# Graph attention with exact-split matmuls on one core: the first keys' copies and halves moved ahead, and SyncE's stores and x loads moved to the start of a period

## The chip, the cores and the metric

One core of one Trainium2 chip. The time is the device time of the kernel in microseconds (us). The core has TensorE (PE; its weight loads are PEld), VectorE (DVE), ScalarE (ACT), GpSimd (POOL) and SyncE (SP). The rows SPq and ACTq are the DMA issues of SyncE and ScalarE.

## The reference

```python
def reference(x, adj, Wq, bq, Wk, bk, Wv, bv):   # x 4096x256, adj 4096x4096
    h = jnp.maximum(_layernorm(x, axis=-1), 0.0)
    q, k, v = h @ Wq.T + bq, h @ Wk.T + bk, h @ Wv.T + bv
    a = q @ k.T / sqrt(256) + adj + adj
    return x + softmax(a, axis=-1) @ v
```

All in float32. The scores are 4096 x 4096, the values 4096 x 256.

## The kernel before, in words

**Arithmetic.** The query and key weights are multiplied into one matrix, so that a score is h times (M h). Every factor of a matmul is split into a high and a low half in fp16, and a product is three matmuls (high by high, high by low, low by high). Scores of two tiles of 128 rows by 1024 keys are made from seven such products instead of eight (a Strassen scheme: the operands T1 to T4 of the keys and S1 to S4 of the queries are sums of the blocks B11, B21, B22 and A11 to A22).

**Start.** x comes in eight groups of 512 rows (`load_x`). For each, VectorE makes the statistics (`statistics`, lines 1041 to 1056), GpSimd the factors (`layernorm_factors`), ScalarE normalises (`normalise`, line 709), TensorE transposes (`transpose_h`, line 1457), ScalarE copies the transpose to SBUF (`copy_h`, line 722), GpSimd makes the key sums (`key_sum_t1` to `t4`, lines 556 to 580), and the operands get a high half (`high_key`, ScalarE, line 735) and a low half (`low_key`, VectorE, line 1064, or GpSimd, line 616). The folded weights get theirs at lines 827 to 832 (ScalarE) and 1256 to 1274 (VectorE). From these TensorE projects the values (`project_v`) and the query side g (`project_g`); g is stored to DRAM (`store_g`) and later read back for one pair of tiles (`load_g`, line 400). Each engine's order in the start is written out by hand, call by call.

**Periods.** Then a loop over n, the period: 64 periods of scores, four for a pair of tiles p = n // 4 (one for each 1024 keys). Every engine has a function `period(n)` that says in which order it works. In period n TensorE makes the seven products of n and weighs (`weigh`, softmax weights times values, line 1443) the unit n - 7 in four pieces; VectorE adds the adjacency (lines 1079 to 1094) and takes the maximum (line 1101), and turns the exponentials of unit u = n - 4 in blocks of 32 (`turn`, line 1128). SyncE and ScalarE then move each half of the turned unit by eight small DMAs into one of three buffers xT (`exchange_a`, line 420, by SyncE; `exchange_b`, line 789, by ScalarE). ScalarE makes the high half of a piece (`high`, line 807) and GpSimd the low half (`low`, line 625). A buffer xT is free when GpSimd is done with the unit three before (`arrival_free`, wait on `split_lo`).

Once per pair: SyncE reads the query side of the next pair (`load_g`, at n % 4 == 0), GpSimd makes the query sums (`query_sums`, lines 592 to 595, at the end of a period with n % 4 == 1), ScalarE the high half (`high_query`, lines 762 and 763, at n % 4 == 2) and GpSimd the low half (`query_low`, line 602, same period). SyncE loads one tile of x for each of the two tiles (`load_xy`, line 379) into a ring of six slots; ScalarE normalises it a second time for the row bias (`h_for_bias`, line 812, at n % 4 == 1 and 2), GpSimd adds bv, VectorE writes the output into the same slot (`finish`, line 1191), and SyncE stores it (`store`, line 385). `refill` (line 372 by way of `load_rows`) loads the next 512 KB of adjacency rows once the exchange of the unit that held them has landed.

A load into a slot waits until the tile that was in it is stored:

```python
            def load_xy(t):
                slot = t % XY
                wait(sp, stored[slot], 16 * (t // XY))
                sp.dma_start(xy[:, slot, :], x_rows[:, t, :]).then_inc(xy_loaded[slot], 16)
```

With XY = 6, tile 2p waits for the store of tile 2p - 6 = 2(p - 3). That store is issued at n % 4 == 3 of the pair p - 1, as the last thing of the period.

All waits stand in the instruction streams: an engine that waits holds up everything behind it in its own order, and for SyncE these are all its later DMA issues.

Of the kernel before, what the change touches and what calls it, by code (L numbers as in the profile page):

```python
# [18 lines left out]
PAIRS = TILES // 2  # L19
# [3 lines left out]
QUADS = 4  # L23
# [25 lines left out]
B11, B21, B22, T3, T1, T2, T4 = range(7)  # L49
# [20 lines left out]
def attention_kernel(nc, x, adj, wq, bq, wk, bk, wv, bv, out):  # L70
# [4 lines left out]
    with ctx:  # L75
# [215 lines left out]
        def unit_in_range(u):  # L291

            return 0 <= u < PERIODS
# [67 lines left out]
        def _(sp):  # L361
# [14 lines left out]
# [5 lines that stand above are left out]
            def store(t):  # L381
                slot = t % XY
                sp.wait_ge(y_done, t + 1)
                count = P // 2 if t >= TILES - 2 else P
                sp.dma_start(out[t * P:t * P + count, :], xy[0:count, slot, :]
                             ).then_inc(stored[slot], 16)
# [26 lines left out]
            def exchange_a(u):  # L413

                sp.wait_ge(turned, 2 * u + 1)
                arrival_free(sp, u)
                row = unit_row(u, 0)
                for k in range(2):
                    for i in range(P // Q):
                        sp.dma_start(arrivals(u)[k * Q:(k + 1) * Q, i].rearrange("p j q -> p (j q)"),  # L420
                                     row[i * Q:(i + 1) * Q, k * CH:(k + 1) * CH]).then_inc(landing(u, 0), 16)
# [77 lines left out]

            def period(n):  # L500
                p, u = n // QUADS, n - EXP_LAG
                if unit_in_range(u - 1):
                    refill(u - 1, 0)
                if n % QUADS == 0 and p + 1 < PAIRS:
                    load_g(p + 1)
                if unit_in_range(u):
                    exchange_a(u)
                if unit_in_range(u - 1):
                    refill(u - 1, 1)
                if n % QUADS == 3 and p >= 2:  # L510
                    store(2 * (p - 2))
                if n % QUADS == 0 and p >= 3:
                    store(2 * (p - 3) + 1)
                if n % QUADS in (0, 1) and 2 <= p < PAIRS:
                    load_xy(2 * p + n % QUADS)

            for n in range(SETUP, PERIODS + WEIGH_LAG + 2):
                period(n)
# [185 lines left out]
        def _(act):  # L704
            def normalise(g, k):
                slot, t = g % len(X_UNITS), g * KT + k
                act.wait_ge(ln_done, g + 1)
                act.wait_ge(x_loaded[slot], 16 * (g // len(X_UNITS) + 1))
                nc.scalar.activation(x_ring[slot][:, k, :], x_ring[slot][:, k, :], ACT.Relu,
                                     scale=ln_all[:, 0, t:t + 1], bias=ln_all[:, 1, t:t + 1]  # L710
                                     ).then_inc(h_done, 1)

            def copy_h(g, c):
                q = g // 2
                if q == 1:
                    act.wait_ge(small_done, 1)
                if q >= 2:

                    low_keys(act, q - 2, B11, B21, B22)
                    act.wait_ge(t_made, 4 * (q - 1))  # L720
                act.wait_ge(h_transposed, DC * g + c + 1)
                nc.scalar.copy(hf[q % 2][g % 2][:, c], hT_ps[c][:]).then_inc(hf_done, 1)

            def high_key(q, i):

                if i in (B11, B21):
                    act.wait_ge(hf_done, 4 * q + i + 1)
                    source = hf[q % 2][0][:, i]
                elif i == B22:
                    act.wait_ge(hf_done, 4 * q + 4)  # L730
                    source = hf[q % 2][1][:, 1]
                else:
                    act.wait_ge(t_made, key_sums(q, i))
                    source = tf[:, i - T3]
                nc.scalar.copy(top[:, i, q, 0], source).then_inc(top_hi, 1)
# [83 lines left out]
            normalise(0, 3)  # L819
            normalise(1, 0)  # L820
            normalise(1, 1)
            normalise(1, 2)
            normalise(1, 3)
            copy_h(0, 0)
            copy_h(0, 1)
            act.wait_ge(scales_done, 1)
            nc.scalar.activation(m_hi[:], m_ps, ACT.Copy, scale=m_scale[:]).then_inc(weights_hi, 1)
            nc.scalar.activation(fold[:, 0], m_ps[:, 1, :], ACT.Copy, scale=m_scale[:]
# [3 lines left out]
            nc.scalar.activation(fold[:, 1], wvT_ps[:, 1, :], ACT.Copy, scale=wv_scale[:]  # L832
                                 ).then_inc(weights_hi, 1)
            copy_h(1, 0)
            high_key(0, B11)
            high_key(0, B21)
            copy_h(1, 1)
            high_key(0, T1)
            high_key(0, B22)
# [160 lines left out]
            u = PERIODS - EXP_LAG  # L1000
# [31 lines left out]
        def _(dve):  # L1032
# [179 lines left out]
            for c in range(DC):  # L1212
# [39 lines left out]
            link(nc.vector.tensor_scalar(inv_omega[:], power[:, 1:2], 1.0 / V_TOP, None, ALU.mult))  # L1252
            nc.vector.tensor_scalar(g_bias[:], small_ps[:, D:D + DC], kappa[:], None, ALU.mult
                                    ).then_inc(scales_done, 1)
            dve.wait_ge(weights_hi, 2)
            nc.vector.scalar_tensor_tensor(m_lo[:].rearrange("p c d -> p (c d)"), bank[1][:],
                                           m_scale[:], m_hi[:].rearrange("p c d -> p (c d)"),
                                           ALU.mult, ALU.subtract).then_inc(weights_lo, 1)
            low_key(0, B11)
            dve.wait_ge(weights_hi, 4)  # L1260
            nc.vector.scalar_tensor_tensor(wv_lo[:].rearrange("p c d -> p (c d)"), bank[0][:],
                                           wv_scale[:], wv_hi[:].rearrange("p c d -> p (c d)"),
# [3 lines left out]
            nc.vector.scalar_tensor_tensor(fold[:, 3], wvT_ps[:, 0, :], wv_scale[:], fold[:, 1],  # L1266
                                           ALU.mult, ALU.add).then_inc(folded, 1)
            statistics(2)
            low_key(0, B21)
            dve.wait_ge(weights_hi, 6)  # L1270
            dve.wait_ge(folded, 2)
            nc.vector.tensor_tensor(ms_lo[:], fold[:, 2], ms_hi[:], ALU.subtract
# [477 lines left out]
```

## Time and profile before

| | us |
|---|---|
| median of 3 runs | 727.5 |
| lowest, highest | 726.57, 727.71 |
| the profiled execution, its own time | 730.97 |
| span of the profiled execution | 729.2 |
| TensorE busy | 691.5 |
| VectorE busy | 598.0 |
| ScalarE busy | 433.7 |
| GpSimd busy | 432.0 |
| mean granted TensorE clock | 0.988 |

The span is what the trace shows, from the first to the last instruction; the execution's own time is 1.8 us longer. The four engines run side by side, so their busy times don't add up to the span. In the rows, a bracket such as [1.84 <-POOL wT L625] at the end is the idle time of that engine just before the row and what ended it.

### The profile page before, as it was taken

To read this page: it belongs to the slowest core of one execution; us is meant where nothing else is said; L and a number is where in the kernel's file an instruction comes from. 1 tells how busy PE (TensorE), PEld (TensorE's weight loads), DVE (VectorE), ACT (ScalarE), POOL (GpSimd) and SP (SyncE) were. 2 spreads that over 40 slices of the span, in tenths; PEclk is the share of its full clock that TensorE was granted. 3 is DMA by queue.
4 is the path that set the end of the run, shared out by engine and by line. 5 is a ranking of instruction groups with operands and counts; after the bars stand their busy time and mean duration, and the time that the engine had idled before them with its cause. 6 is when DMAs were issued, how large, how long until landed. Compare 5 with 4: busy or idle time off the path is not lost.

```text
span 729.2 us, 14700 instructions
## 1 busy us (share of the span) xinstructions
PE 691.5 (95%) x4799; PEld 472.2 (65%) x4799; DVE 598.0 (82%) x1282; ACT 433.7 (59%) x732; POOL 432.0 (59%) x436
## 2 busy tenths in 40 slices
PE   4589999899989899999999999999999999999988
PEld 4455554566757576666666666666666676666766
DVE  4889877879777788888797878797887978887996
ACT  3799663566565566574665656656656565656530
POOL 1789603556565656565565657565646566564667
PEclk7799999999999999999999999999999999999999
DMA  7298588898979899998989898989889898987473
GB/s 263 104 285 224 141 232 232 239 242 228 245 183 235 220 259 223 246 238 212 243 232 241 221 251 202 266 225 256 227 227 247 234 234 240 243 223 196 111 190 77
DMA packets 93244, 161.06 MB, mean 221 GB/s; under 512 B 20976, under 2 KB 41840, under 8 KB 93168
## 3 DMA queue, kind: packets, MB, share of 16 engines
q1 hardware_dynamic: 68432, 126.41, 65.7%
q10 hardware_dynamic: 24736, 33.72, 18.7%
q8 instruction: 38, 0.62, 0.4%
q14 instruction: 38, 0.31, 0.2%
HBM read 80.35 MB, written 8.39 MB: 122 GB/s over the span
## 4 chain that ended last, share of the span: by engine, by line
PE 64%; DVE 9%; DMA 8%; issue 6%; POOL 4%; ACTq 3%; SPq 3%; ACT 3%; DVEq 0%; POOLq 0%
PE bank L1443 35%; PE bank L1504 28%; DMA xT<-rows 4%; ACTq L789 3%; DMA xy<-in_x 3%; SPq L420 2%; POOL wT L625 2%; DVE rows L1128 1%; DVE stats L1046 1%; DVE rows L1101 1%; ACT wT L807 1%; DMA rows<-in_x 1%; DVE top L1137 1%; POOL a_op L602 1%; DVE row_max L1162 1%
## 5 line engine op out<-in xcount | busy, mean ns | idle before, releaser
L625 POOL TENSOR_TENSOR wT<-xT,wT 128x512 f16<-128x512 f32 x233 | 268.8, 1165 | 219.3 <-ACT wT L807 217.7
L1443 PE MATMUL bank<-v_sb,wT 128*128 128x256 f16 x2796 | 344.0, 273 | 7.2 <-POOL wT L625 4.2
L1504 PE MATMUL bank<-top,a_op 128*128 128x512 f16 x1344 | 330.8, 379 | 4.5 <-DVE chunk_max L1101 2.3
L1443 PEld LDWEIGHTS bank<-v_sb,wT 128*128 128x128 f16 x2796 | 272.4, 98 | 91.0 <-POOL wT L625 6.3
L1504 PEld LDWEIGHTS bank<-top,a_op 128*128 128x128 f16 x1344 | 130.8, 98 | 114.5 <-DVE chunk_max L1101 3.6
L778 ACT ACTIVATE rows<-rows,exp_bias,exp_scale 128x1024 f32<-128x1024 f32 x128 | 158.7, 1240 | 58.1 <-issue 31.3
L807 ACT CAST wT<-xT 128x512 f16<-128x512 f32 x233 | 137.3, 609 | 87.2 <-PE bank L1443 42.1
L1101 DVE CUSTOM_DVE_ANT_0 rows<-bank,rows 128x512 f32<-128x512 f32 x256 | 173.5, 680 | 10.7 <-PE bank L1504 2.3
L1128 DVE STREAM_TRANSPOSE rows<-rows 128x1024 f32<-128x1024 f32 x128 | 158.3, 1239 | 9.9 <-ACT rows L778 9.7
L1086 DVE SCALAR_TENSOR_TENSOR rows<-rows,adj_scale,bank 128x512 f32<-128x512 f32 x64 | 47.7, 745 | 48.0 <-PE bank L1504 48.0
L1079 DVE SCALAR_TENSOR_TENSOR rows<-rows,adj_scale,bank 128x512 f32<-128x512 f32 x64 | 47.6, 744 | 20.2 <-PE bank L1504 19.3
L769 ACT ACTIVATE rows<-rows,adj_scale 128x512 f32<-128x512 f32 x64 | 46.2, 722 | 25.5 <-issue 17.3
L1094 DVE SCALAR_TENSOR_TENSOR rows<-rows,adj_scale,bank 128x512 f32<-128x512 f32 x64 | 47.2, 737 | 12.7 <-PE bank L1504 12.7
L812 ACT ACTIVATE h_tile<-xy,ln_all 128x256 f32<-128x256 f32 x32 | 19.1, 600 | 61.1 <-DMA xy<-in_x 61.1
L602 POOL TENSOR_TENSOR a_op<-g_pair,a_op 128x512 f16<-128x512 f32 x15 | 17.6, 1174 | 37.2 <-ACT a_op L763 37.2
L1443 PE MATMUL bank<-v_sb,top 128*128 128x256 f16 x276 | 31.5, 273 | 2.2 <-DVE top L1137 1.3
L1443 PEld LDWEIGHTS bank<-v_sb,top 128*128 128x128 f16 x276 | 25.6, 98 | 7.9 <-POOL top L625 1.9
L1443 PE MATMUL bank<-xT,top 128*128 128x256 f16 x144 | 21.0, 285 | 10.1 <-DVE top L1064 6.9
L1443 PEld LDWEIGHTS bank<-xT,top 128*128 128x128 f16 x144 | 14.2, 102 | 15.6 <-DVE top L1064 7.0
L778 ACT ACTIVATION_READ_ACCUMULATOR rows<-rows,exp_bias,exp_scale 128x1 f32 x128 | 23.9, 187 | 0.0
L1142 DVE CUSTOM_DVE_ANT_0 h_tile<-h_tile,wqbk_row,rbias 128x256 f32<-128x256 f32 x32 | 23.3, 729 | 0.1
L632 POOL TENSOR_TENSOR xy<-xy,bv_row 128x256 f32<-128x256 f32 x32 | 23.2, 729 | 0.0
(115 smaller groups left out, 463.0 us busy)
## 6 DMA issues: line engine op xcount, KB each, us to landing
rows<-in_adj SPq DMA_DIRECT2D x128, 512.0 KB, 5.8
xT<-rows SPq DMA_DIRECT2D x488, 64.0 KB, 3.6
xT<-rows ACTq DMA_DIRECT2D x488, 64.0 KB, 4.1
rows<-in_x SPq DMA_DIRECT2D x8, 512.0 KB, 6.2
xy<-in_x SPq DMA_DIRECT2D x32, 128.0 KB, 5.7
g_scratch<-xT SPq DMA_DIRECT2D x16, 256.0 KB, 3.3
g_pair<-g_scratch SPq DMA_DIRECT2D x15, 256.0 KB, 7.2
out_y<-xy SPq DMA_DIRECT2D x30, 128.0 KB, 5.1
```

The costliest lines, as they stand in the source:

```text
L602: nc.gpsimd.tensor_tensor(a_op[:, p % 2, 1, 0:4].rearrange("p (t c) q -> p c t q", t=2), g_pair[:], a_op[:, p % 2, 0, 0:4].rearrange("p (t ...
L625: nc.gpsimd.tensor_tensor(split_piece(m, 1), exchanged(m), split_piece(m, 0), ALU.subtract).then_inc(split_lo, 1)
L769: nc.scalar.activation(part, part, ACT.Copy, scale=adj_scale[:]).then_inc(adj_scaled, 1)
L778: nc.scalar.activation(row, row, ACT.Exp, scale=exp_scale[:], bias=exp_bias[:, p % 2, t:t + 1], accum_out=unit_sum(u, part)).then_inc(expe ...
L807: nc.scalar.copy(split_piece(m, 0), exchanged(m)).then_inc(split_hi, 1)
L1079: nc.vector.scalar_tensor_tensor(part, part, adj_scale[:], t_ps[n % 2][:], ALU.mult, ALU.add).then_inc(t_read[n % 2], 1)
L1086: nc.vector.scalar_tensor_tensor(part, part, adj_scale[:], t_ps[n % 2][:], ALU.mult, ALU.add).then_inc(t_read[n % 2], 1)
L1094: nc.vector.scalar_tensor_tensor(part, part, adj_scale[:], t_ps[n % 2][:], ALU.mult, ALU.add).then_inc(t_read[n % 2], 1)
L1101: return nc.vector.tensor_tensor_reduce(out=row, in0=ps[:], in1=row, scale=1.0, scalar=-3.0e38, op0=ALU.add, op1=ALU.max, accum_out=chunk_ ...
L1128: nc.vector.transpose(unit_row(u, part), unit_row(u, part)).then_inc(turned, 1)
L1443: return nc.tensor.matmul(out_ap, stationary, moving, start=first, stop=last)
L1504: last = nc.tensor.matmul(ps[:], s, mv, start=first and k == 0, stop=k == 2, skip_group_check=True)
```

## The change

It has two parts, and nothing in them changes what is computed.

In the start, ScalarE copies the first group's transpose and casts the high halves of the first two key operands (B11, B21) between the normalisations (1, 1) and (1, 2), ahead of the weights; VectorE makes their low halves ahead of the weights' low halves. In the periods, SyncE does the odd tile's store and the x load first, then exchange_a, then the first refill and load_g, then the second refill; the even tile's store stays at the end.

```diff
             def period(n):
                 p, u = n // QUADS, n - EXP_LAG
+                if n % QUADS == 0 and p >= 3:
+                    store(2 * (p - 3) + 1)
+                if n % QUADS in (0, 1) and 2 <= p < PAIRS:
+                    load_xy(2 * p + n % QUADS)
+                if unit_in_range(u):
+                    exchange_a(u)
                 if unit_in_range(u - 1):
                     refill(u - 1, 0)
                 if n % QUADS == 0 and p + 1 < PAIRS:
                     load_g(p + 1)
-                if unit_in_range(u):
-                    exchange_a(u)
                 if unit_in_range(u - 1):
                     refill(u - 1, 1)
                 if n % QUADS == 3 and p >= 2:
                     store(2 * (p - 2))
-                if n % QUADS == 0 and p >= 3:
-                    store(2 * (p - 3) + 1)
-                if n % QUADS in (0, 1) and 2 <= p < PAIRS:
-                    load_xy(2 * p + n % QUADS)
...
             normalise(1, 1)
+            copy_h(0, 0)
+            high_key(0, B11)
+            copy_h(0, 1)
+            high_key(0, B21)
             normalise(1, 2)
             normalise(1, 3)
-            copy_h(0, 0)
-            copy_h(0, 1)
             act.wait_ge(scales_done, 1)
...
             copy_h(1, 0)
-            high_key(0, B11)
-            high_key(0, B21)
             copy_h(1, 1)
...
+            low_key(0, B11)
+            low_key(0, B21)
             dve.wait_ge(weights_hi, 2)
...
-            low_key(0, B11)
             dve.wait_ge(weights_hi, 4)
...
             statistics(2)
-            low_key(0, B21)
             dve.wait_ge(weights_hi, 6)
```

**SyncE, one group of four periods in the middle of the kernel.** xT<-rows are the exchanges, rows<-in_adj the adjacency rows, g_pair the query side of the next pair, out_y the stores, xy<-in_x the tiles of x. Before, the group that begins at n % 4 == 0 behind a store:

```order
L385 DMA out_y<-xy 128x256
L372 DMA rows<-in_adj 128x1024
L400 DMA g_pair<-g_scratch 128x512
L420 DMA xT<-rows 32x512 x8
L372 DMA rows<-in_adj 128x1024
L385 DMA out_y<-xy 128x256
L379 DMA xy<-in_x 128x256
L372 DMA rows<-in_adj 128x1024
L420 DMA xT<-rows 32x512 x8
L372 DMA rows<-in_adj 128x1024
L379 DMA xy<-in_x 128x256
```

The same stretch with the change:

```order
L385 DMA out_y<-xy 128x256 x2
L379 DMA xy<-in_x 128x256
L420 DMA xT<-rows 32x512 x8
L372 DMA rows<-in_adj 128x1024
L400 DMA g_pair<-g_scratch 128x512
L372 DMA rows<-in_adj 128x1024
L379 DMA xy<-in_x 128x256
L420 DMA xT<-rows 32x512 x8
L372 DMA rows<-in_adj 128x1024 x2
```

The two stores now stand together, the x load stands directly behind them and ahead of the eight exchanges, and the load of g_pair has moved from ahead of the exchanges to behind them.

**VectorE in the start**, from the last of the scaling factors on. top<-rows are the low halves of B11 and B21, the xT and a_op rows the weights' low halves and folds:

```order
 L1253 TENSOR_SCALAR g_bias<-bank,kappa 128x2
-L1256 SCALAR_TENSOR_TENSOR xT<-bank,m_scale,xT 128x512
-L1064 TENSOR_TENSOR top<-rows,top 128x512
-L1261 SCALAR_TENSOR_TENSOR xT<-bank,wv_scale,xT 128x512
-L1264 SCALAR_TENSOR_TENSOR a_op<-bank,m_scale,a_op 128x256
-L1266 SCALAR_TENSOR_TENSOR a_op<-bank,wv_scale,a_op 128x256
+L1064 TENSOR_TENSOR top<-rows,top 128x512 x2
+L1258 SCALAR_TENSOR_TENSOR xT<-bank,m_scale,xT 128x512
+L1262 SCALAR_TENSOR_TENSOR xT<-bank,wv_scale,xT 128x512
+L1265 SCALAR_TENSOR_TENSOR a_op<-bank,m_scale,a_op 128x256
+L1267 SCALAR_TENSOR_TENSOR a_op<-bank,wv_scale,a_op 128x256
```

Both low halves now stand ahead of all the weights' low halves; the second one stood behind statistics(2).

## Rows read from the trace of the kernel before

**Rows 1.** The page, busy time of each engine (share of the span) and instructions
```profile
PE 691.5 (95%) x4799; PEld 472.2 (65%) x4799; DVE 598.0 (82%) x1282; ACT 433.7 (59%) x732; POOL 432.0 (59%) x436
```

**Rows 2.** Busy time by stretches: us, PE PEld DVE ACT POOL, clock, DMA share, GB/s
```profile
160.00:180.00 20.00, 19.47 (x138) 13.21 (x137) 17.21 (x41) 13.39 (x23) 12.40 (x12) 1.00 0.90 219
...
200.00:220.00 20.00, 18.16 (x129) 12.22 (x127) 15.97 (x37) 12.24 (x21) 11.65 (x11) 1.00 0.80 193
220.00:260.00 40.00, 37.80 (x264) 25.55 (x263) 31.25 (x69) 22.48 (x39) 23.84 (x24) 1.00 0.88 216
260.00:300.00 40.00, 40.00 (x286) 27.73 (x284) 32.63 (x73) 25.68 (x43) 23.79 (x24) 1.00 0.94 237
```

**Rows 3.** Waits over the whole span: us in total, times, longest us
```profile
ACT h_tile L812 <- DMA xy<-in_x: 61.1, 27, 4.9
...
POOL a_op L602 <- ACT a_op L763: 37.2, 14, 4.8
...
SPq L245 <- POOL wT L625: 41.8, 17, 4.7
```

**Rows 4.** Chain that ended last, 185 to 210 us: start us, us, what
```profile
185.14 0.54 SPq L385
...
185.72 4.79 DMA xy<-in_x
...
199.15 4.75 issue
...
206.96 0.61 PE bank L1443 x4
```

**Rows 5.** Timeline of SyncE, one group of periods: start us, us, engine, line
```profile
486.31 5.80 SPq L420 DMA_DIRECT2D xT<-rows  x8
492.15 0.58 SPq L372 DMA_DIRECT2D rows<-in_adj  x1
492.78 0.46 SPq L385 DMA_DIRECT2D out_y<-xy  x1
493.55 0.33 SPq L372 DMA_DIRECT2D rows<-in_adj  x1
493.99 0.44 SPq L400 DMA_DIRECT2D g_pair<-g_scratch  x1
495.61 5.18 SPq L420 DMA_DIRECT2D xT<-rows  x8
...
502.57 0.59 SPq L379 DMA_DIRECT2D xy<-in_x  x1
```

**Rows 6.** Landing times of the stores (line 385), then of g_pair (line 400)
```profile
DMA to landing us min/median/max: 2.0/5.1/8.0
...
DMA to landing us min/median/max: 3.1/7.2/9.6
```

**Rows 7.** Timelines of VectorE, GpSimd and TensorE in the same group
```profile
484.05 1.24 DVE L1128 STREAM_TRANSPOSE rows<-rows 128x1024 f32<-128x1024 f32 x1
...
506.77 0.46 POOL L592 TENSOR_TENSOR comb<-g_pair 128x128 f32<-128x128 f32 x1
...
509.38 1.16 POOL L625 TENSOR_TENSOR wT<-xT,wT 128x512 f16<-128x512 f32 x1 [0.67 <-ACT wT L807]
...
512.54 1.47 PE L1443 MATMUL bank<-v_sb,wT 128*128 128x256 f16 x12
```

**Rows 8.** Timeline of the start, 20 to 36 us
```profile
21.25 1.34 DVE L1064 TENSOR_TENSOR top<-rows,top 128x512 f16<-128x512 f32 x1 [1.19 <-ACT top L735]
...
22.51 0.74 DVE L1261 SCALAR_TENSOR_TENSOR xT<-bank,wv_scale,xT 128x512 f16<-128x512 f32 x1
...
26.29 1.65 DVE L1064 TENSOR_TENSOR top<-rows,top 128x512 f16<-128x512 f32 x1
...
27.99 2.74 PE L1443 MATMUL bank<-xT,top 128*128 128x256 f16 x12 [6.94 <-DVE top L1064]
...
35.63 0.45 POOL L592 TENSOR_TENSOR comb<-xT 128x128 f32<-128x128 f32 x1
```

## The prediction

> **What bounds the kernel now.** I read the page first, then the table by stretches, the waits, the chain, and last the timelines of single engines. TensorE is busy 691.5 of 729.2 us [rows 1], so a change is worth only what it does to the 37.7 us in which TensorE stands idle. The stretches say where those are in the periodic part: 0.53 us in 160 to 180, 1.84 us in 200 to 220, 2.20 us in 220 to 260, and from 260 on TensorE is full [rows 2]. So the periodic part holds 4.6 us to gain and no more, however long another engine waits there.
>
> The waits say what ScalarE and GpSimd stood still for: ScalarE's second normalisation (h_tile, line 812) waited 61.1 us in 27 places for the x tile, and GpSimd's low halves of the query operand 37.2 us for ScalarE's high halves [rows 3]. The chain ties the two to TensorE. SyncE stores an output tile at 185.14 and only then issues the x load at 185.72, which lands after 4.79 us; ScalarE's work goes on behind it, GpSimd waits 4.75 us, and TensorE begins at 206.96 [rows 4], after the hole of 1.84 us that stands in its stretch. An x load that comes earlier takes this hole away.
>
> **The change, part by part.** (1) *Periodic part, the gain.* The loads of x move from the end of a period of SyncE to its start, so they go out ahead of eight exchanges (5.18 to 5.80 us of issues, [rows 5]) and the row loads; in the group worked out below, 502.57 becomes 498.1, 4.5 us earlier. That is more than the mean wait of 61.1 / 27 = 2.3 us. I take all 4.6 us as gained. Bounds: 0 (another wait behind it takes over) and 4.6.
>
> (2) *Periodic part, the price.* In the first period of every group of four the x load needs a slot of the ring of six whose tile was stored last: load_xy waits on stored, for tile 2p-6. Before, 9.8 us lay between that store (492.78) and the load (502.57), and the store had landed [rows 5, 6]. Now the store stands directly in front of it, with only the odd tile's store between. SyncE therefore stands still for the landing of a store, and behind it on the same queue are exchange_a (eight transfers), the row load, and load_g. Before, load_g was issued ahead of exchange_a. Who waits for load_g is query_sums on GpSimd, and behind that low(m), whose result TensorE needs.
>
> I work it out on the group at 486 to 514 us [rows 5 to 7]. The exchange of the last period of a group began at 486.31. It waits for a transpose that ended at 484.05 + 1.24 = 485.3, and for a buffer that GpSimd frees (SyncE waited 41.8 us in 17 places for that, [rows 3]); since ScalarE and so GpSimd come earlier without the x wait, I take the middle, 485.8. Eight issues take 5.5 (5.18 and 5.80 in the rows): 491.3. Two row loads at 0.6: 492.5, where the store goes out. It lands after the median of 5.1: 497.6. The x load, 0.5: 498.1. Eight issues: 503.6. One row load: 504.2, where load_g goes out, against 493.99 before. It lands after the median of 7.2: 511.4. The four sums took 509.38 - 506.77 - 0.67 (the wait in brackets) = 1.94, and the low piece 1.16 [rows 7]: 514.5. TensorE's block of twelve begins at 512.54 and needs that piece for its last four matmuls; the eight ahead of them are two thirds of it, some 0.9 us: 513.4. So TensorE comes 1.1 us short. There are 12 such groups (a load_g with a store in front: p = 3 to 14), and TensorE is full there, so nothing absorbs it: 12 x 1.1 = 13.2 us lost.
>
> Two other things are queued behind the same wait. The row load moves from 493.55 to 503.6 and its data are wanted two periods later. No engine waits for a row load in the rows of before, so I cost it at nothing; this is the thinnest cover in the change, and a price there would come on top. The exchange itself starts at 498.1 instead of 495.61; its data are read two periods on, so that costs nothing.
>
> (3) *The store's landing, by a page.* The rows give the store 2.0/5.1/8.0 us as shortest, median and longest, and the load of the query pair 3.1/7.2/9.6 us [rows 6]. The Trainium skill, page "DMA: Bandwidth & Descriptors", section "Anatomy of one DMA", gives about 2.0 us fixed plus bytes over 436 GB/s, which would be an estimated 2.3 us for the 128 KB store and 2.6 us for the 256 KB load; by that page load_g would be home well before it is needed and the price would be zero. The medians of the rows are taken, since these transfers share the engines with exchanges.
>
> (4) *The start.* On VectorE the second key's low half stands behind statistics(2) and takes 1.65 us, and the first one's stands ahead of the weights' low half, takes 1.34 us, and lets that begin at 22.51 [rows 8]. Both move to where VectorE waits for ScalarE, about 18.3 to 19.7. ScalarE pays with two copies and two casts ahead of the weights, which makes the weights some 0.5 us later and the transposes of group 1 some 2 us later; TensorE had a hole of 6.94 us there, until 27.99. Walking VectorE's chain forward, the weights' low half begins near 20.9 (1.6 us earlier), and another 1.65 us drops out before statistics(3): 3.2 us at most. GpSimd's own chain (key sums, first factors) starts some 0.6 us later and takes part of that back. They meet at query_sums(0), which began at 35.63 [rows 8]. Bounds 0 and 3.2; I take 1.7 us, a little over the middle. Behind that point every engine does the same work as before, so I let the rest follow unshortened.
>
> **Sum.** +13.2 - 4.6 - 1.7 = +6.9 us. The profiled execution took 730.97 us (span 729.2, 1.8 around it), 3.5 above the median of 727.5; it would go to 737.9, and the median to 734.4. A run of this kernel tells about 0.2%, 1.5 us, from no change.
>
> **Rivals.** *The landing is hidden (the other side).* If the sum of part 2 is 1.1 us shorter, GpSimd finishes in time: exchange_a at 485.3 instead of 485.8 and twice 5.2 instead of 5.5 us of issues give just that. Then only the gains are left: 727.5 - 4.6 - 1.7 = 721.2. For it: the margin is small against a chain of 28 us. Against it: the medians used are medians, not long cases, and a landing longer than the median costs while a shorter one gives nothing back. The point from which it decides: load_g issued before 503.1, that is 9.1 us later than before.
>
> *The price is larger.* If exchange_a stays with GpSimd at 486.3, issues take 5.8 us, and load_g lands somewhat later than its median (9.6 is the longest), the lateness is 2.5 us a group: 30 - 6.3 = +23.7, 751.2. For it: two row loads and eight exchanges now go out in a burst ahead of each. Against it: TensorE's period gets longer, which thins out the transfers.
>
> *It comes out even.* With 0.5 us a group, gain and price cancel: 12 x 0.5 = 6.0 against 6.3, 727.2. That is also what would be seen if ScalarE's waits only change their name and the start gives nothing.
>
> **Chances.** Forecast (a price of about 0.7 to 1.8 us a group) 0.42, larger price 0.20, even 0.10, hidden 0.28. Slower by over 0.2%: 0.42 + 0.20 = 0.62; within 0.2%: 0.10; faster: 0.28. The range takes in the hidden case and the larger price: 720.5 to 752; what a price of over 2.5 us a group would give lies outside, and so does a start worth its full 3.2 us with the price at nothing. The slower cases by themselves span 730 to 752.
>
> **What would show it.** Right: SyncE's load of x in the first period of a group waits for DMA out_y<-xy, 4 to 6 us, some 13 times; GpSimd's L592 waits for DMA g_pair<-g_scratch, 4 us or more, 12 times; TensorE has a hole before four matmuls of line 1443 once a group, put down to GpSimd's low pieces; ScalarE's wait of h_tile on the x tile is gone; TensorE's first fp16 matmul starts near 23 us instead of 28. Wrong: L592 does wait, but TensorE has no hole (the margin was larger), or load_g is issued less than 9.1 us later than before. If the row loads of the adjacency show up as VectorE's releaser at line 1079, the price sits there and is larger than I say. If query_sums(0) begins at 35.6 as before, the start was worth nothing.

## The result and the profile after

The change takes 726.56 us (median of 20 runs, 723.93 to 731.5) against 728.09 us for the kernel before (20 runs, 726.31 to 732.95): a ratio of 0.9969, 95% interval 0.9954 to 0.9984. The medians lie 1.5 us apart; the ratio says 2.3 us faster, between 1.2 and 3.3. The forecast was 734.4 us, slower. In some executions the granted clock was lower and the time longer (two of the four of run 6 below); all ratios leave such executions out. The profiled execution took 727.77 us (span 726.0), that of before 730.97.

The page of the changed kernel, busy time, and median landing of the DMAs (KB each, us):

```profile
PE 693.0 (95%) x4799; PEld 473.2 (65%) x4799; DVE 602.9 (83%) x1282; ACT 437.0 (60%) x732; POOL 432.1 (60%) x436
...
xy<-in_x SPq DMA_DIRECT2D x32, 128.0 KB, 6.5
...
g_pair<-g_scratch SPq DMA_DIRECT2D x15, 256.0 KB, 4.4
out_y<-xy SPq DMA_DIRECT2D x30, 128.0 KB, 5.5
```

TensorE does the same work as in [rows 1], 693.0 us against 691.5; what the time gained is idle time of TensorE. Line g_pair is the one to notice: 4.4 us, where [rows 6] had 7.2.

The waits of the changed kernel (us in total, times, longest us), GpSimd and TensorE first, then SyncE's DMA queue:

```profile
POOL comb L592 <- DMA g_pair<-g_scratch: 32.6, 14, 5.1
POOL a_op L602 <- ACT a_op L763: 12.8, 13, 3.3
...
DVE rows L1079 <- DMA rows<-in_adj: 3.0, 2, 1.6
PE bank L1443 <- POOL wT L625: 2.0, 4, 1.4
...
SPq L379 <- DMA out_y<-xy: 65.8, 13, 6.4
SPq L245 <- POOL wT L625: 53.8, 28, 3.5
```

ScalarE's wait for x, 61.1 us in [rows 3], is gone. In its place SyncE waits 13 times, 5.1 us each, for the landing of the store (line 379), and GpSimd 14 times for the query pair (line 592). One of the 14 is no part of the periods: it stands at 84 us (3.14 us), and every trace has one there, before too (4.46). But GpSimd's mean wait is only 32.6 / 14 = 2.3 us, and TensorE waits for GpSimd's low pieces 2.0 us in the whole span, 1.6 of them in the periodic part.

The group that the prediction works out, timeline of SyncE in the changed kernel (start us, us):

```profile
486.81 1.08 SPq L372 DMA_DIRECT2D rows<-in_adj  x2
487.93 0.99 SPq L385 DMA_DIRECT2D out_y<-xy  x2
493.83 0.34 SPq L379 DMA_DIRECT2D xy<-in_x  x1
494.27 5.20 SPq L420 DMA_DIRECT2D xT<-rows  x8
499.52 0.57 SPq L372 DMA_DIRECT2D rows<-in_adj  x1
500.21 1.53 SPq L400 DMA_DIRECT2D g_pair<-g_scratch  x1
```

and what followed on GpSimd and TensorE:

```profile
507.18 0.45 POOL L592 TENSOR_TENSOR comb<-g_pair 128x128 f32<-128x128 f32 x1 [5.06 <-DMA g_pair<-g_scratch]
...
510.29 0.61 PE L1443 MATMUL bank<-v_sb,wT 128*128 128x256 f16 x4 [1.40 <-POOL wT L625]
```

From the store to load_g 12.3 us pass (11.7 in the prediction), GpSimd waits 5.06 us, and TensorE's last four matmuls 1.40 us (forecast 1.1). So the mechanism is there, and for this group even the size. But this load took 6.9 us to land, the longest of all, and its issue 1.53 us. The one at 466.50 waited 4.10 us and cost TensorE 0.19 us; there the pair landed in 4.2 us, but the store ahead had taken 7.0. The other eleven waited 0.72 to 2.84 us and cost TensorE nothing. In these two groups some 3.7 us of the wait were free: 5.06 - 1.40 = 3.66, 4.10 - 0.19 = 3.91. I call this free part the slack.

The start of the changed kernel (timeline of VectorE and TensorE, then GpSimd):

```profile
17.05 1.28 DVE L1064 TENSOR_TENSOR top<-rows,top 128x512 f16<-128x512 f32 x2
...
21.34 1.47 PE L1443 MATMUL bank<-xT,top 128*128 128x256 f16 x12
...
33.27 0.75 POOL L592 TENSOR_TENSOR comb<-xT 128x128 f32<-128x128 f32 x1 [0.36 <-ACT xT L743]
```

Both low halves are done by 17.05 + 1.28 = 18.33 us (in [rows 8] the first began at 21.25), TensorE's first fp16 matmuls start at 21.34 instead of 27.99, and query_sums(0) at 33.27 instead of 35.63, 2.4 us earlier.

By stretches (us, busy PE PEld DVE ACT POOL, clock, DMA share, GB/s), the changed kernel:

```profile
120.00:140.00 20.00, 14.29 (x93) 8.35 (x92) 12.65 (x26) 9.50 (x17) 7.69 (x8) 1.00 0.87 241
140.00:260.00 120.00, 120.00 (x848) 82.45 (x846) 102.02 (x217) 75.08 (x124) 73.82 (x75) 1.00 0.88 232
260.00:400.00 140.00, 139.51 (x986) 95.80 (x984) 117.45 (x246) 87.26 (x144) 86.22 (x88) 1.00 0.88 237
400.00:540.00 140.00, 138.41 (x979) 95.41 (x978) 117.91 (x252) 84.07 (x138) 82.45 (x83) 1.00 0.83 229
```

The x wait's holes of [rows 2] are gone (140 to 260 us is full), 400 to 540 us has 1.59 us of holes where the kernel before had 0.35, and 120 to 140 us is emptier than before (14.29 against 16.43). Experiment 11 is about this last one. The clock is at 1.00 in all these stretches, the upper of its two levels (2.4 GHz).

### The profile page after: what moved, and what is told of

It reads as the page before. It is cut to its first block, busy times and chain, and to the rows that moved or that the text cites. A ratio compares the mean times of both kernels' runs of the same rounds, so it can differ in the third digit from the quotient of the medians.

```text
span 726.0 us, 14700 instructions
## 1 busy us (share of the span) xinstructions
PE 693.0 (95%) x4799; PEld 473.2 (65%) x4799; DVE 602.9 (83%) x1282; ACT 437.0 (60%) x732; POOL 432.1 (60%) x436
## 4 chain that ended last, share of the span: by engine, by line
PE 67%; SPq 8%; DVE 8%; DMA 7%; issue 4%; POOL 3%; ACT 2%; ACTq 1%; DVEq 0%; POOLq 0%
PE bank L1443 37%; PE bank L1504 30%; SPq L420 5%; DMA g_pair<-g_scratch 2%; DMA out_y<-xy 2%; DVE rows L1128 2%; DMA rows<-in_x 1%; SPq L409 1%; DVE rows L1101 1%; DMA v_sb<-xT 1%; ACTq L789 1%; DVE top L1137 1%; SPq L372 1%; SPq L391 1%; POOL wT L625 1%
## 5 line engine op out<-in xcount | busy, mean ns | idle before, releaser
L807 ACT CAST wT<-xT 128x512 f16<-128x512 f32 x233 | 139.7, 611 | 131.4 <-PE bank L1443 77.0
L778 ACT ACTIVATE rows<-rows,exp_bias,exp_scale 128x1024 f32<-128x1024 f32 x128 | 158.7, 1240 | 62.2 <-issue 28.4
L1094 DVE SCALAR_TENSOR_TENSOR rows<-rows,adj_scale,bank 128x512 f32<-128x512 f32 x64 | 47.1, 736 | 10.4 <-PE bank L1504 10.3
L592 POOL TENSOR_TENSOR comb<-g_pair 128x128 f32<-128x128 f32 x15 | 6.8, 454 | 32.6 <-DMA g_pair<-g_scratch 32.6
L1443 PE MATMUL bank<-top,xT 128*128 128x512 f16 x72 | 19.4, 400 | 5.9 <-ACT xT L743 5.9
```

Source lines behind the costliest of these rows:

```text
L778: nc.scalar.activation(row, row, ACT.Exp, scale=exp_scale[:], bias=exp_bias[:, p % 2, t:t + 1], accum_out=unit_sum(u, part)).then_inc(expe ...
L807: nc.scalar.copy(split_piece(m, 0), exchanged(m)).then_inc(split_hi, 1)
L1094: nc.vector.scalar_tensor_tensor(part, part, adj_scale[:], t_ps[n % 2][:], ALU.mult, ALU.add).then_inc(t_read[n % 2], 1)
L1443: return nc.tensor.matmul(out_ap, stationary, moving, start=first, stop=last)
```

## The experiments

The theory after the result: (a) the start gives about what was forecast; (b) SyncE's new wait happens as forecast but costs almost nothing, since GpSimd may come some 3.7 us late (the slack) and the query pair lands sooner than it used to; (c) beyond that slack, lateness costs TensorE one for one. The rivals: the start's gain is given back later, and the wait on the landing costs in every group while something else pays it back. Diffs are against the changed kernel. Times are medians; ratios are to the kernel before, run in the same session on the same chip.

**1. The start alone.** SyncE's period as before, the new start.

```diff
-                if n % QUADS == 0 and p >= 3:
-                    store(2 * (p - 3) + 1)
-                if n % QUADS in (0, 1) and 2 <= p < PAIRS:
-                    load_xy(2 * p + n % QUADS)
+                if unit_in_range(u - 1):
+                    refill(u - 1, 0)
+                if n % QUADS == 0 and p + 1 < PAIRS:
+                    load_g(p + 1)
                 if unit_in_range(u):
                     exchange_a(u)
-                if unit_in_range(u - 1):
-                    refill(u - 1, 0)
-                if n % QUADS == 0 and p + 1 < PAIRS:
-                    load_g(p + 1)
...
+                if n % QUADS == 0 and p >= 3:
+                    store(2 * (p - 3) + 1)
+                if n % QUADS in (0, 1) and 2 <= p < PAIRS:
+                    load_xy(2 * p + n % QUADS)
```

> Only the start's reordering (ScalarE, VectorE); SyncE's periods as before. Theory A (the start's gain is given back in 107 to 125 us, where SyncE's eight exchanges, the g stores and the landing of the last value move stand): scores of period 7 (line 1079) begin 1.9 us earlier than before (116.4 against 118.3), those of period 8 at 131.9 +- 0.5 as before, and the whole kernel is within 1 us of before (727 to 729). Theory B (the start keeps its gain, SyncE's part is worth nothing): period 8 also begins 1.5 to 2 us earlier and the kernel takes 1.5 to 2 us less than before.

Measured: 727.69 us (12 runs) against 729.32, ratio 0.9975 [0.9951, 0.9999], so 1.6 to 1.8 us are kept, close to the forecast term of 1.7; the interval reaches from 0.1 to 3.6. The time is that of theory B, but this one trace doesn't show where it was won: period 7 began at 117.65 (before 118.30), and period 8 at 132.74, later than before (131.91). The other traces settle it. Period 7 began at 118.4 on average in the three traces with the old start (before, runs 2 and 5) and at 116.6 in the ten with the new start and nothing else changed there (the change and runs 1, 3, 4, 6 to 10 and 12); period 8 at 132.7 (131.9 to 133.4) and at 131.3 (129.7 to 132.7). So 1.8 us of lead at period 7 leave 1.4 at period 8. The stretch between the two took 13.6 to 15.0 us with the old start and 13.4 to 15.8 with the new one: that is scatter, and the rival that the gain is given back there falls.

**2. SyncE's order alone.** The start of before (all moves of ScalarE and of VectorE undone), the new period.

```diff
             normalise(1, 1)
-            copy_h(0, 0)
-            high_key(0, B11)
-            copy_h(0, 1)
-            high_key(0, B21)
             normalise(1, 2)
             normalise(1, 3)
+            copy_h(0, 0)
+            copy_h(0, 1)
```

> Only SyncE's new period order; the start as before. Theory A: this carries the whole difference. The holes of 160 to 260 us (4.6 us) are gone, some 2 us of new holes in front of GpSimd's low pieces in one to four groups, total 2 to 3 us less than before. Theory B: gain and price cancel, within 0.5 us of before.

Measured: 728.93 us (11 runs), 0.9993 [0.9977, 1.001]. SyncE waited for the store 13 times, 64.9 us, and line 592 13 times, 28.9 us, longest 3.6. The part that was forecast at 13.2 - 4.6 = +8.6 us is worth -0.5 us, with no more than +0.7 in the interval. TensorE never waited for a low piece in the periodic part. Gain and price are both small: the time is that of theory B, within 0.5 us of before.

**3 and 10. The query pair first.** load_g ahead of the store, so that no landing stands in front of it.

```diff
                 p, u = n // QUADS, n - EXP_LAG
+                if n % QUADS == 0 and p + 1 < PAIRS:
+                    load_g(p + 1)
                 if n % QUADS == 0 and p >= 3:
                     store(2 * (p - 3) + 1)
...
                     refill(u - 1, 0)
-                if n % QUADS == 0 and p + 1 < PAIRS:
-                    load_g(p + 1)
```

> The change with load_g as the first thing of the period, ahead of the odd store and of the x load that waits for a landing. Theory A (what is left of the price is load_g's lateness): GpSimd's wait of L592 on g_pair falls from 32.6 us to under 3 us, TensorE's holes of 260 to 580 us (2.2 us) vanish, 1.5 to 2.5 us less than the change. Theory C (the price sits in the exchanges or the adjacency rows that stand behind the x load's wait): holes and time stay as with the change.

> The change with load_g put first in SyncE's period, as in e3_query_first, a second time. Theory (the wait on the store's landing still costs the groups whose lateness passes the slack): L592's waits under 5 us in sum, and the time 1.0 to 2.5 us below e9_change_again, ratio to the kernel before about 0.994. Rival (the gain of e3 was scatter between executions): within 0.5 us of e9_change_again.

Measured: 725.63 us, 0.9939 [0.9923, 0.9955], in the first session, and 725.44, 0.9956 [0.9939, 0.9973], in the second, beside 726.28 for the change. GpSimd's wait for the pair shrinks to the one of the start, 3.7 us at 85 to 86 us, in both runs; in the periods it is gone. What the pair's lateness still costs in the change is thus some 0.8 us in the session that holds both, less than the 1 to 2.5 us that I expected of run 10, and within the intervals of both kernels. SyncE itself still waits for the store in these runs (56.5 and 52.2 us).

**4 and 8. No wait on the landing.** A ring of seven slots, so that tile 2p waits for tile 2p - 7, stored long before; run 8 has load_g first as well.

```diff
-XY = 6
+XY = 7
```

> The change with seven slots instead of six in the ring of x tiles, so the x load's slot was stored a whole pair earlier: the wait on the store's landing goes, nothing else. Theory A: SyncE's wait of line 379 on out_y (65.8 us, 13 times) is gone, load_g goes out about 5 us earlier, L592 waits under 3 us, time as e3 within 1 us. With SyncE's queue not drained by that wait, the query pair's landing should go back from its 4.4 us median towards the 7.2 us of before, and the x load in the group's first period from 2.3 us to over 5 us. Theory C: the rows are late all the same, time as the change.

> load_g first in the period and seven slots: no wait on a store's landing and no late query pair. Theory A: L592 waits under 4 us in all, line 379 never waits; holes of 140 to 680 us under 1.5 us; within 1 us of load_g first alone (which had 0.9939 of before), since its remaining wait of SyncE cost nothing. If the wait of SyncE costs something by itself: 1 to 3 us faster than that.

Measured: 726.0 us, 0.9954 [0.9932, 0.9977], and 725.33, 0.9954 [0.9935, 0.9973]. SyncE's wait at line 379 is gone in both. Taking 65 us of waiting from SyncE moves the time by about 1 us, and with load_g first by nothing that shows. Run 4 missed two of its expectations: GpSimd's waits for the pair fell to 9.9 us and not under 3, and the pair's landing rose to 5.4 us only, not near 7.2. The rise of x's landing did come: 5.0 us at the least.

**5. The kernel before, a second trace.**

> The kernel before once more, for a second trace of it. The profiled execution of before took 3.5 us more than its median. Theory A1 (its holes in the periodic part are larger than usual): a second trace shows TensorE's idle time from 140 to 680 us well under the 5.1 us of the first, 1.5 to 3.5 us. Theory A2 (the holes are a fixed part of the kernel): 4.5 to 5.5 us again, in the same places (before four matmuls of line 1443 near 204, 242 and 248 us).

Measured: one run, 729.61 us. TensorE's holes between 140 and 680 us are 0.17 + 0.74 + 0.70 + 0.93 = 2.5 us here, against 5.2 in the first trace, although ScalarE waits as long for x (65.3 us, 61.1 in the first). The forecast's 4.6 us came from an execution 3.5 us above the median; about half of it was that execution's.

**6. The query pair much later.** load_g one period on, behind the second refill and the x load.

```diff
+                if n % QUADS == 1 and p + 1 < PAIRS:
+                    load_g(p + 1)
                 if unit_in_range(u):
                     exchange_a(u)
                 if unit_in_range(u - 1):
                     refill(u - 1, 0)
-                if n % QUADS == 0 and p + 1 < PAIRS:
-                    load_g(p + 1)
```

> The change with load_g another step later: behind the second row load and the second x load, ahead of the next period's exchange, about 1.5 us later, and no longer close behind the queue's pause. Theory A (GpSimd's lateness is free up to about 3.5 us and costs TensorE one for one from there; the change stayed below because the query pair landed in 4.4 us): L592 waits 5 to 7 us in each of 12 groups, TensorE has a hole of 1.5 to 3.5 us in each, 18 to 40 us slower than the change, and the landing's median goes back over 5.5 us. Theory C (GpSimd's lateness is hidden somewhere else): L592 waits as long as that, but the kernel is within 3 us of the change.

Measured: 747.68 and 756.19 us in the two executions that the ratio counts, 1.0312 [1.0248, 1.0376] (the median of all four is 757.99). Its waits, and the group with the longest:

```profile
POOL comb L592 <- DMA g_pair<-g_scratch: 67.1, 14, 6.9
...
PE bank L1443 <- POOL wT L625: 19.4, 13, 3.3
...
325.04 0.46 POOL L592 TENSOR_TENSOR comb<-g_pair 128x128 f32<-128x128 f32 x1 [6.93 <-DMA g_pair<-g_scratch]
...
328.15 0.61 PE L1443 MATMUL bank<-v_sb,wT 128*128 128x256 f16 x4 [3.31 <-POOL wT L625]
```

A mean wait of 4.8 us instead of 2.3, and TensorE has the hole in eleven groups. 6.93 - 3.31 = 3.62 us, the same slack. So the price that I forecast exists; it begins some 1.4 us above the mean wait of the changed kernel. The holes don't stay alone: the granted clock, 1.00 in the changed kernel from 140 us on, has a mean here of

```profile
140.00:260.00 120.00, 114.81 (x784) 77.14 (x782) 93.74 (x200) 68.13 (x114) 69.34 (x72) 0.97 0.79 215
260.00:400.00 140.00, 133.39 (x915) 90.07 (x914) 109.31 (x233) 80.85 (x133) 76.74 (x77) 0.98 0.78 218
```

(the 0.97 and 0.98 behind the busy times). The same 4799 matmuls kept TensorE busy for 704.4 us instead of 693.0. The trace is 754.4 - 726.0 = 28.4 us longer than that of the change: 17.4 us are waits for low pieces (19.4 against 2.0), and nearly all the rest is slower matmuls (11.4). So a us of lateness beyond the slack made a hole of one us, but it cost the kernel about 1.6 us here.

**7. The exchange first.** The order of the change with the stores and the x load put back at the end. Against the kernel before, the exchange stands ahead of the first row load and load_g instead of behind them.

```diff
-                if n % QUADS == 0 and p >= 3:
-                    store(2 * (p - 3) + 1)
-                if n % QUADS in (0, 1) and 2 <= p < PAIRS:
-                    load_xy(2 * p + n % QUADS)
                 if unit_in_range(u):
                     exchange_a(u)
...
                     store(2 * (p - 2))
+                if n % QUADS == 0 and p >= 3:
+                    store(2 * (p - 3) + 1)
+                if n % QUADS in (0, 1) and 2 <= p < PAIRS:
+                    load_xy(2 * p + n % QUADS)
```

> Of SyncE's part only the exchange first and load_g behind it; odd store and x loads at the end of the period as before. Theory A: no wait of line 379, load_g goes out near where it would with seven slots, 5 us earlier than with the change, L592 waits under 12 us in all; ScalarE waits again for the x tile, and for longer than before (over 80 us in all), since the x load is now behind the exchange and both row loads. If ScalarE's waits on x cost TensorE what I took for before (4.6 us), this is 3 to 5 us slower than the ring of seven; if they cost under 1.5 us, it is within 2 us of it.

Measured: 744.24 us, 1.0196 [1.0161, 1.0232]. A miss: 3 to 5 us more than the ring of seven was the most that I had in mind, and it is 18 (726.0 for run 4). ScalarE's wait in it:

```profile
ACT h_tile L812 <- DMA xy<-in_x: 84.1, 24, 7.5
```

with holes of TensorE behind the x tile's chain (line 1191, 6.1 us), GpSimd (5.6) and ScalarE (5.0). I had looked at the query pair alone. What follows is read from the order and this trace; no run took the moves apart. Both row loads now stand behind the exchange and ahead of the x load, whose median landing is 7.4 us here, and everything of SyncE's period stands behind the exchange's wait for a buffer (125.2 us in 30 places, 41.8 in [rows 3]). ScalarE's wait for x went from a longest of 4.9 us to 7.5. So the x loads of before seem to have stood at the edge of a slack of their own: what they cost there was small, but some 3 us more on the longest of them go with 16 us of time.

**9. The change again.** No edit.

> The change itself once more, as the measure for the other three kernels of this call. Slack theory (the low piece may come about 3.6 us late for nothing): ratio 0.997 again, 13 waits of query_sums at L592 with a mean of 2 to 3 us, of which none to three are above 3.6 us and show a hole of TensorE before a low piece. Rival (the wait costs in every group and something else pays it back): holes of TensorE released by POOL wT in most groups of this second trace.

Measured: 726.28 us (12 runs), 0.997 [0.9953, 0.9987]. Its waits:

```profile
POOL comb L592 <- DMA g_pair<-g_scratch: 27.5, 13, 3.5
```

All 13 (12 in the periods and the one of the start) are 3.5 us or less, and no hole of TensorE before a low piece shows in the periodic part. The rival (a cost in every group that is paid back) falls.

**12. One step later.** load_g behind the second refill instead of ahead of it.

```diff
-                if n % QUADS == 0 and p + 1 < PAIRS:
-                    load_g(p + 1)
                 if unit_in_range(u - 1):
                     refill(u - 1, 1)
+                if n % QUADS == 0 and p + 1 < PAIRS:
+                    load_g(p + 1)
```

> The change with load_g one step later in SyncE's period, behind the second refill of row loads and ahead of the x load. Slack theory (free up to about 3.6 us, one for one beyond): the waits at L592 grow from a mean of 2.3 us by about 1 us, more groups pass 3.6 us, and the time is 1 to 10 us above e9_change_again. Rival (the position of load_g within the period does not matter as long as it is issued behind the x store's landing): within 0.5 us of e9_change_again.

Measured: 743.07 us, 1.0207 [1.0187, 1.0228], 16.8 us above run 9: the direction of the slack theory, but beyond its upper end of 10. Landing times of line 400, waits, and one group of run 12:

```profile
DMA to landing us min/median/max: 3.1/5.8/7.1
...
POOL comb L592 <- DMA g_pair<-g_scratch: 54.3, 14, 6.2
...
PE bank L1443 <- POOL wT L625: 11.3, 10, 2.3
...
625.77 1.09 SPq L372 DMA_DIRECT2D rows<-in_adj  x2
626.96 0.38 SPq L400 DMA_DIRECT2D g_pair<-g_scratch  x1
```

and the same place in run 9, which has its x load at 609.28 as run 12 has at 619.49:

```profile
615.61 0.59 SPq L372 DMA_DIRECT2D rows<-in_adj  x1
616.31 0.42 SPq L400 DMA_DIRECT2D g_pair<-g_scratch  x1
```

The issue moved by 626.96 - 619.49 - (616.31 - 609.28) = 0.4 us. The landing grew by 5.8 - 4.4 = 1.4 us, with one more row load of 512 KB ahead in the queue. Together 1.8 us, which is what the mean wait shows (3.9 instead of 2.1), and that is enough to bring eight of the 13 groups over the edge: the order of the change stands 2 us from a loss of 17. Of the 16.8 us the trace holds 10.3 (span 734.4 against 724.1), as much as its holes before low pieces (10.9 in the periods); TensorE's busy time is that of run 9; it was the fastest of the five runs, and what the others lost more isn't in a trace.

*How large the slack is.* Runs 6 and 12 and the change give 21 groups with such a hole. Wait minus hole is 3.3 to 4.1 us in 14 of them and 1.9 to 2.9 in seven. From the end of GpSimd's wait to TensorE's last four matmuls it is 3.1 us (four sums and a low piece) each time, so the slack is what lies between GpSimd's being ready and TensorE's need, less 3.1. In run 12 GpSimd was ready 6.4 us ahead of TensorE in the group at 313.34 (slack 3.3), and 5.3 us in the group at 354.04 (slack 2.2), where its piece before had started later.

**11. The stretch from 104 to 128 us.** Later periods are 9.8 us apart on VectorE, but from period 7 to period 8 it is 13.4 to 15.8 us in the traces of all the kernels so far (13.6 before, 15.8 in the change, 14.4 in run 9). The chain of waits of the changed kernel there:

```profile
104.19 7.42 DMA v_sb<-xT
111.68 0.56 SPq L420
...
118.68 0.58 SPq L391
...
119.31 3.07 DMA g_scratch<-xT
```

and TensorE behind it:

```profile
124.75 1.05 PE L1443 MATMUL bank<-v_sb,wT 128*128 128x256 f16 x8 [3.49 <-ACT wT L807]
```

The exchange of unit 1 needs a buffer that the last copy of v frees, and that lands after 7.42 us; the last store of g is issued behind the eight exchanges; ScalarE's exchange_b(2) waits for that store to land; and TensorE for the high half behind it. Run 11 is run 10 with two calls moved, one in SyncE's list and one in ScalarE's:

```diff
+            store_g(7)
             exchange_a(1)
-            store_g(7)
...
+            evict_g(7, 1)
             exchange_b(1, 0, 0)
-            evict_g(7, 1)
```

> e10_query_first_again, with SyncE's store_g(7) ahead of exchange_a(1) and ScalarE's evict_g(7,1) ahead of exchange_b(1,0,0). Theory (between 107 and 125 us the store of the query sums' product lands late because its issue stands behind eight transposing loads that wait for v_sb, and high(2) waits for it): the hole of TensorE before the second piece of weigh (PE L1443 released by ACT wT L807, 3.5 us in the change) goes, period 8's scores start 1 to 2.5 us earlier, and the time is 1 to 2.5 us below e10. Rival (the next wait in that stretch, the exponential or the turn of the chunks, takes its place): hole gone or not, the time is within 0.5 us of e10.

Measured: 721.68 us (719.78 to 722.2, 5 runs), 0.9903 [0.9886, 0.9919], and run 10 beside it 725.44, 0.9956. The row with ACT wT L807 before TensorE's second piece is gone, TensorE is busy 23.02 of the 24 us from 104 to 128 instead of 20.68 (run 10 first, then run 11):

```profile
104.00:128.00 24.00, 20.68 (x109) 11.00 (x108) 15.54 (x35) 8.10 (x14) 5.71 (x5) 0.93 0.83 213
104.00:128.00 24.00, 23.02 (x136) 13.01 (x135) 19.10 (x42) 10.60 (x19) 8.96 (x9) 1.00 0.85 225
```

Period 8's first adjacency sum starts at 126.81 instead of 131.73, and period 7 to period 8 takes 10.8 us, which none of the other 13 traces comes near. The time falls by 3.8 us, more than the 1 to 2.5 expected. Which of the two moved calls did it wasn't tried. This is the best kernel of the study, 6.8 us below the kernel before and 4.6 below the change.

## Why the prediction was wrong

*The x loads (gain 4.6).* Right in kind: ScalarE's wait for x is gone and the holes of [rows 2] with it. Too large: from 140 to 680 us the traces with the old period have 5.2, 2.5 and 1.9 us of holes (before, run 5, run 1), mean 3.2, and those with the new one 2.2, 1.3 and 0.8 (after, run 9, run 2), mean 1.4. That is 1.8 us of gain, with the new period's price already in it. The forecast took the 4.6 us of one long execution off a median.

*SyncE's new wait.* Right: 13 waits on the store, and load_g behind the store by 11.8 to 13.8 us in the 12 groups, 12.6 on average, where 11.7 was forecast. The rival "the landing is hidden" wanted load_g issued less than 9.1 us later than before, which did not happen (12.3 us behind the store in the group worked out, instead of 1.2); still the landing was hidden.

*The price (12 x 1.1 = 13.2 us): the step that failed.* Two inputs made it. I gave the load of the query pair its median of before, 7.2 us; behind the pause it lands in 4.4. And I worked out one group and multiplied it by 12. In that group the number came out close (1.40 us measured), but it is the worst of the 13, and it came out so by a landing of 6.9 us and an issue of 1.53. With 4.4 for 7.2 the sum of the prediction itself gives 1.1 - 2.8 = -1.7 us a group, no hole. GpSimd was to come 511.4 - 506.77 = 4.6 us late in each of the 12 groups; it came 2.4 us late on average, which is about what is left when load_g goes out 0.9 us later behind the store and lands 2.8 us sooner. Measured at TensorE: 1.6 us in all in one trace of the change, none in the other. So of the signs that were named, "L592 waits 4 us or more, 12 times" (two times) and "a hole once a group" failed, and the sign of being wrong, a wait without a hole, is what came. Runs 6 and 12 show that the threshold was taken about right (4.6 us of lateness for a hole of 1.1 is 3.5 us of slack, measured 3.3 to 4.1 in two groups of three and 1.9 to 2.9 in the others), and that beyond it the price comes.

*The rival that came closest.* "It comes out even" gave 727.2 us, and 726.6 was measured, but that is luck: it had 0.5 us a group against the full 6.3 us of gain. The runs show almost no price, and of the 6.3 us of gain 2.3 by times (runs 1 and 2).

*The landing, by a page.* The prediction set the price by the Trainium skill, "DMA: Bandwidth & Descriptors", section "Anatomy of one DMA", at zero, and I took the rows. That section gives its fit for the path by way of GpSimd (SWDGE); these transfers are SyncE's, so the estimate was borrowed from another path. The measured outcome is nearer to the page's zero, but not for its durations. The store took 5.5 us where the estimate from the page was 2.3, the pair 4.4 where it was 2.6. Only a load right behind SyncE's wait for the store comes near it: the group's first x load, 128 KB, takes 2.5 us after the issue at 413.85 (estimate 2.3; 2.0 to 3.5 in the 13 groups); the next one, with a row load and the pair ahead of it, 7.0.

*The row loads.* The cover held: VectorE waited 3.0 us in two places for them in one trace, and nowhere in the other.

*The start (1.7 us).* Right in size, as far as the intervals tell: 1.6 to 1.8 by run 1, and 1.4 us of lead at period 8 on average over the traces. query_sums(0) came 2.4 us earlier, between the 1.7 and the bound of 3.2. One input was off to the safe side: the two low halves were carried over at the 1.34 and 1.65 us of [rows 8], but in their new place they took 0.68 us each. In the old place GpSimd's key sums and a low half of its own ran beside them, in the new one GpSimd stood idle (until 20.16); that this is the reason was not tried. "I let the rest follow unshortened" was not checked either: run 11 shows that a chain of its own decides the stretch from period 7 to 8, and its scatter of 2.4 us from trace to trace hides a gain of this size in any single one.

**The sum by what was measured:** -1.8 (run 1) - 0.5 (run 2) = -2.3 us, against -2.3 by the ratio of the two kernels (-1.5 by their medians). The intervals are 1.8, 1.2 and 1.1 us either way, so the agreement to a tenth is luck.

What stays open: how much of run 11's 3.8 us came with the clock (granted 0.93 from 104 to 128 us in run 10, 1.00 in run 11), why GpSimd is ready later in some groups of runs 6 and 12, which of run 7's moves cost its 16 us, and what the other four executions of run 12 lost beyond its traced one. Whether a ring of seven slots adds anything to run 11 was not tried.

## What to carry to other kernels

A transfer's duration belongs to its place in the queue, not to the transfer: when a change makes a queue wait empty ahead of a load, take the landing of that load from rows behind such a wait, not from the median of the old place. The same went for two VectorE instructions, which took half as long in their new place. Price a repeated loss from several groups and from the slack of the engine that finally waits, and take a second trace before counting small holes as gain. And look how far the slack still reaches: an order that measures the same as its neighbour may stand 2 us from a loss of 2%.

## What the runs showed of the hardware

- The same 256 KB load on the same queue landed (median) in 7.2 us close behind a store and a row load, 4.4 in the changed order, 5.4 in the same order without SyncE's pause (run 4), 5.8 with a second row load ahead (run 12), and 6.1 and 6.3 at the head of the period (runs 3 and 10). By these medians the pause was worth 1.0 us of the landing, the row load of 512 KB 1.4 us.
- With holes of up to 3.3 us once a group, the granted clock's mean fell to 0.97 in 140 to 260 us and 0.98 in 260 to 400 us in run 6; in the changed kernel, with almost none, it was 1.00 there. Inside run 6 it was 0.91 in 280 to 300 and in 320 to 340 us, each with one hole (2.39 and 3.31 us), and 1.00 in 300 to 320; a mean between the levels says that part of the time was at the lower one (1.2 GHz). A hole did not always bring it down: in run 12, with one of 2.27 us before 275.55, it stayed at 1.00 in 280 to 300 us. In the start of the change it was 0.74 in 28 to 40 us, behind a hole of 5.62 us before 29.73.
- One issue of a DMA can take 1.53 us where the same issue takes 0.42 in other groups (the pair's, at 500.21 and 420.08). Runs 6 and 12 have single ones of 1.39 and 1.34 us.
- The same VectorE instruction (a low half of 128x512) took 1.34 and 1.65 us in all three traces with the old start, with GpSimd at work beside it, and 0.68 us in the start of the change (also in run 9), with GpSimd idle.
